# A different order in the second half of each head's slot, and the low part of score tile 3 made by VectorE instead of GpSimd, in an attention and mixture-of-experts kernel

### What does this kernel compute?

```python
mod = (silu(c) @ wmod).reshape(B, 6, 1, D)         # sa, ca, ga, sb, cb, gb; ga and gb pushed away from 0
h = layernorm(x) * (1 + ca) + sa                   # x: 8 x 1024 x 256
x = x + ga * attn(h)                               # 16 heads of width 64
h = layernorm(x) * (1 + cb) + sb
x = x + gb * ffn(h)                                # 8 experts, each takes its 512 best tokens

# attn
proj = einsum('bpv,havn->bhapn', h, w_qkv)         # q, k, v
attn = softmax(q @ k.T / 8)                        # 1024 x 1024 per head
out  = (attn @ v).transpose(0, 2, 1, 3).reshape(B, P, H * N) @ w_o
```

### What was edited?

On TensorE `scores(g, 5)` moves ahead of `max_tile(g + 1, 5)`, and `max_tile(g + 1, 6)` moves ahead of the values. On ScalarE the exponential and the high part of tile 5 no longer stand behind `norm_high(…, 1)`. On VectorE `reduce_max(g + 1, 6)` moves ahead of `value_low`, and the low part of tile 3 of each head stands between `reduce_max(g + 1, 4)` and `collect(g - 1, 2)`. On GpSimd that tile is left out, `scale_pair` 2 and 3 stand behind tiles 4 and 5 and no longer both behind tile 4, and `norm_low` is spread over other tiles. The waits for low parts count on two semaphores, one for each engine.

```diff
+    DVE_LOW = 3
...
+        def low_by_dve(n):
+            g, j = divmod(n, NQ)
+            return j % 2 == 1 if g == G - 1 else j == DVE_LOW
+
+        low_no = {}
+        for n in range(G * NQ):
+            low_no[n] = sum(1 for m in low_no if low_by_dve(m) == low_by_dve(n)) + 1 if n < NQ else None
+        for n in range(NQ, G * NQ):
+            g, j = divmod(n, NQ)
+            if g < G - 1:
+                low_no[n] = low_no[j] + g * (1 if low_by_dve(n) else NQ - 1)
+            else:
+                low_no[n] = (g if low_by_dve(n) else g * (NQ - 1)) + j // 2 + 1
...
# GpSimd
-                    if g + 1 < G or j % 2 == 0:
+                    if not low_by_dve(g * NQ + j):
                         low(g * NQ + j)
...
-                    if g > 0 and j == 4:
-                        scale_pair(g - 1, 2)
-                        scale_pair(g - 1, 3)
-                    if next_norm(g) and j == 4:
-                        norm_low(next_norm(g), 0)
-                        norm_low(next_norm(g), 1)
-                    if next_norm(g) and j in (5, 6):
-                        norm_low(next_norm(g), j - 3)
+                    if g > 0 and j in (4, 5):
+                        scale_pair(g - 1, j - 2)
+                    if next_norm(g) and j in (4, 5):
+                        norm_low(next_norm(g), j - 4)
+                    if next_norm(g) and j == 7:
+                        norm_low(next_norm(g), 2)
+                        norm_low(next_norm(g), 3)
...
# ScalarE
             def exp_tile(n):
                 act.wait_ge(st_mm, n + 1)
-                j = n - (G - 1) * NQ
...
-                elif n >= RB:
-                    act.wait_ge(plo_ok, n - RB + 1)
+                if n >= RB:
+                    act.wait_ge(plo_odd if low_by_dve(n - RB) else plo_ok, low_no[n - RB])
...
+                exp_tile(n + 5)
+                phi_tile(n + 5)
                 if next_norm(g):
                     norm_high(next_norm(g), 1)
-                exp_tile(n + 5)
-                phi_tile(n + 5)
...
# VectorE
-            def low_odd(j):
-                n = (G - 1) * NQ + j
+            def low_odd(g, j):
+                n = g * NQ + j
...
                 if more:
                     reduce_max(g + 1, 4)
+                low_odd(g, DVE_LOW)
                 if g > 0:
                     collect(g - 1, 2)
...
+                if more:
+                    reduce_max(g + 1, 6)
                 if values_first(g):
                     value_low(*values_first(g))
...
                 if more:
-                    reduce_max(g + 1, 6)
                     reduce_max(g + 1, 7)
...
# TensorE, weighted(g, p)
-                        if q == 0 and not last:
-                            pe.wait_ge(plo_ok, n + kb + 1)
...
+                        if q == 0:
+                            pe.wait_ge(plo_odd if low_by_dve(n + kb) else plo_ok, low_no[n + kb])
...
# TensorE, slot
+                scores(g, 5)
                 if more:
                     max_tile(g + 1, 5)
                 if g > 0:
                     weighted(g - 1, 3)
                 if next_norm(g):
                     turn_norm(next_norm(g), 1)
-                scores(g, 5)
+                if more:
+                    max_tile(g + 1, 6)
                 if values_first(g):
                     values(*values_first(g))
                 if next_norm(g):
                     turn_norm(next_norm(g), 2)
-                if more:
-                    max_tile(g + 1, 6)
                 scores(g, 6)
```

More of the change, by code:

```diff
@@ L992, in _ @@
                 if not more:
-                    low_odd(1)
+                    low_odd(g, 1)
                 if g > 0:
@@ L1005, in _ @@
                     lows(g + 2, 1)
-                if not more:
-                    low_odd(3)
                 if more:
                     reduce_max(g + 1, 4)
+                low_odd(g, DVE_LOW)
                 if g > 0:
@@ L1026, in _ @@
                 if not more:
-                    low_odd(5)
+                    low_odd(g, 5)
                 if more:
-                    reduce_max(g + 1, 6)
                     reduce_max(g + 1, 7)
@@ L1037, in _ @@
                 if not more:
-                    low_odd(7)
+                    low_odd(g, 7)
                 if more:
```

### What does the profiler show before the change?

The page is one execution under the profiler, slowest core; times in us unless marked ns, Lnnn a source line. Parts: engine busy times, 40 slices in busy tenths (PEclk is TensorE's granted clock), DMA queues, the critical chain, the costliest instruction groups (busy, mean ns, idle before and its releaser), DMA issues. The chain is left out here.

```text
span 3978.6 us, 77240 instructions
## 1 busy us (share of the span) xinstructions
PE 3468.1 (87%) x30155; PEld 2211.5 (56%) x30155; DVE 2289.9 (58%) x4535; ACT 2682.1 (67%) x2939; POOL 2855.1 (72%) x2134
## 2 busy tenths in 40 slices
PE   4888999999999999999999999999999999983687
PEld 2455555555555555555555655555555555552566
DVE  4555556555555565555555565555655556546564
ACT  2777777777777677776777777776776777760354
POOL 1687768887697768886797778886887768760464
PEclk7999999999999999999999999999999999995898
DMA  4211121211111121211112211212121111103253
GB/s 94 62 38 46 39 56 42 55 45 49 38 49 49 46 55 40 56 45 50 41 44 55 51 48 37 59 45 53 44 54 45 37 39 48 50 26 72 61 128 76
DMA packets 244243, 205.48 MB, mean 52 GB/s; under 512 B 65952, under 2 KB 238504, under 8 KB 243888
## 3 DMA queue, kind: packets, MB, share of 16 engines
q1 hardware_dynamic: 236208, 187.94, 18.8%
q0 software_dynamic: 7680, 12.72, 1.6%
HBM read 75.96 MB, written 23.39 MB: 25 GB/s over the span
## 5 line engine op out<-in xcount | busy, mean ns | idle before, releaser
L536 POOL TENSOR_TENSOR p_lo<-prob,p_hi 128x1024 f16<-128x1024 f32 x1020 | 2169.8, 2130 | 789.6 <-ACT p_hi L686 782.5
L680 ACT ACTIVATE prob<-st_ps,exp_scale 128x1024 f32<-128x1024 f32 x1024 | 1136.6, 1110 | 699.4 <-PE st_ps L1168 699.2
L823 DVE TENSOR_REDUCE row_max<-max_ps 128x1 f32<-128x512 f32 x2048 | 1305.2, 683 | 372.3 <-PE max_ps L1146 327.3
L686 ACT ACTIVATE p_hi<-prob 128x1024 f16<-128x1024 f32 x1024 | 1082.9, 1058 | 67.6 <-ACT prob L680 1.9
L1146 PE MATMUL max_ps<-k_hl,q_hh 128*128 128x512 f16 x2048 | 660.1, 384 | 287.0 <-DVE row_max L823 270.3
L1168 PE MATMUL st_ps<-q_lc,k_h 128*128 128x512 f16 x2048 | 637.7, 394 | 6.7 <-ACT q_lc L645 6.1
L1193 PE MATMUL pv_ps<-v_all,p_hi 128*128 128x129 f16 x8144 | 629.3, 220 | 9.0 <-DVE pv_inv L837 6.1
L1161 PE MATMUL st_ps<-q_hh,k_hl 128*128 128x512 f16 x2048 | 632.4, 391 | 0.0
L1193 PEld LDWEIGHTS pv_ps<-v_all,p_hi 128*128 128x128 f16 x8144 | 501.0, 98 | 132.8 <-DVE pv_inv L837 43.5
L1146 PEld LDWEIGHTS max_ps<-k_hl,q_hh 128*128 128x128 f16 x2048 | 199.5, 98 | 591.0 <-DVE row_max L823 429.6
L1202 PE MATMUL pv_ps<-v_all,p_lo 128*128 128x65 f16 x8144 | 413.3, 193 | 0.5 <-DVE p_lo L853 0.4
(11 more groups left out here) (258 smaller groups left out, 3390.8 us busy)
## 6 DMA issues: line engine op xcount, KB each, us to landing
q_hh<-qk_hi SPq DMA_DIRECT2D x512, 64.0 KB, 2.0
k_hl<-qk_hi SPq DMA_DIRECT2D x256, 64.0 KB, 1.9
k_h<-qk_hi SPq DMA_DIRECT2D x256, 64.0 KB, 2.0
k_hl<-qk_lo SPq DMA_DIRECT2D x256, 64.0 KB, 2.0
q_lc<-qk_lo SPq DMA_DIRECT2D x256, 64.0 KB, 2.1
w_sb<-in_L_ffn_w_dram SPq DMA_DIRECT2D x16, 1024.0 KB, 6.4
w<-w_dram SPq DMA_DIRECT2D x126, 128.0 KB, 2.3
xin<-in_L_attn_inputs_dram SPq DMA_DIRECT2D x8, 1024.0 KB, 6.2
```

The source lines that it names most:

```text
L536: nc.gpsimd.tensor_tensor(p_lo[:, n % RP, :], prob[:, n % RB, :], p_hi[:, n % RP, :], ALU.subtract).then_inc(plo_ok, 1)
L680: nc.scalar.activation(prob[:, n % RB, :], st_ps[n % 2][:], ACT.Exp, scale=exp_scale[:, 0:1]).then_inc(exp_ok, 1)
L686: nc.scalar.activation(p_hi[:, n % RP, :], prob[:, n % RB, :], ACT.Copy).then_inc(phi_ok, 1)
L823: nc.vector.tensor_reduce(row_max[:, i, h:h + 1], max_ps[:, half_cols(h)], AX.X, ALU.max).then_inc(max_red, 1)
```

### How long did it take before?

| | |
|---|---|
| measured time, median of 3 (lowest, highest) | 3973.91 us (3961.49, 3978.27) |
| time of the profiled execution | 3980.32 us |
| its span | 3978.6 us |
| mean granted TensorE clock | 0.946 |
| busy: TensorE (PE) | 3468.1 us, 87% |
| busy: GpSimd (POOL) | 2855.1 us, 72% |
| busy: ScalarE (ACT) | 2682.1 us, 67% |
| busy: VectorE (DVE) | 2289.9 us, 58% |

### What was expected?

TensorE was taken as the limit, losing mostly waits for VectorE's row maxima. About 2.0 us a slot go and 0.5 to 0.9 return, 140 to 190 us over 127 slots; 150 taken: 3825 us, between 3750 and 3925.

### What happened to the run time?

Run time went down by 5.8%.

The change made the kernel faster: 3746.25 us (3743.45 to 3748.56) against 3976.09 us of the kernel before, ratio 0.942, interval 0.939 to 0.946, or 230 us less.

What follows compares the result with a forecast made beforehand.

Steps and rivals of the forecast that it cites:

- TensorE as the limit: In the slots TensorE is the limit, losing mostly its wait for VectorE's row maxima: 157.0 us in 2000 us.
- What the order removes: Reduction of tile 6 runs ahead of the values' low part, removing the wait at the last maximum tile; about 2.0 us go.
- What the low part on VectorE adds: 1.225 us on VectorE ahead of the third collect: new wait of some 1.1 us; 0.5 to 0.9 us a slot back.
- The rival that the prediction named: VectorE falls behind every slot, later reductions hold TensorE up by more than 2.1 us; about 4020 us; chance of slower 0.07.
- GpSimd off the path: GpSimd loses 2.13 us of work a slot, which lies off the path.
- Scores 5 ahead of maximum tile 5: On TensorE, scores 5 made earlier keep it at work while VectorE reduces tile 4, and feed ScalarE sooner.
- The sum: About 2.0 us go, 0.5 to 0.9 come back: 1.1 to 1.5 us a slot, 127 slots, 140 to 190 us.
- a phase that might shift: Something taken off the 140 to 190 us for a shifting phase and slots with short values chains; 150 us taken.

### Why was the prediction right in direction and too small?

**The main cause of the measured gain is the new order on TensorE and VectorE, which took away TensorE's long wait ahead of the last row-maximum tile (1.79 us in the slot shown) and, with it, the half-clock stretches that followed the wait in about every second slot (136.5 us in 2000 us before, none after).** With the order alone, and GpSimd still making all low parts, the kernel took 3628 us, 356 us less than before (ratio 0.911, interval 0.909 to 0.913). VectorE making the low part of tile 3 gave about 118 us of that back.

**TensorE as the limit: right.** The prediction held that TensorE bounds the slots and loses mostly its waits for VectorE's reductions, 157.0 us in a window of 2000 us. After the change that wait is not among those listed, and with the order alone TensorE was busy for 1932 of the 2000 us.

**What the order removes: the step that failed, by its size.** The prediction took off the wait alone, about 2.0 us a slot. With the order alone the kernel gained 356 us in 127 slots, 2.8 us a slot. The missing term is TensorE's clock, which the prediction put at nothing. In the kernel before, TensorE idled for 1.79 us, and the stretch from 1469.9 us that followed ran at a granted clock of 0.50, the 1.2 GHz level: a pair of 512-column matmuls took 1.06 us and not 0.59. From 1000 to 3000 us there were 36 such stretches, 136.5 us in all, and each had a wait of 1.79 us or more ahead of it; with the order alone 5 were left, 17.1 us in all, and after the whole change none. The mean granted clock of the window was 0.97 before and 1.00 after.

That the wait caused it was shown by a kernel in which 12 useless matmuls filled the wait, while the order and the release stayed as they were: 6 stretches were left, 20.5 us in all, and it took 87 us less (ratio 0.979, interval 0.977 to 0.981), or 0.68 us a slot. The few stretches that were left there and with the order alone have no wait over 0.8 us ahead of them, so they have another cause, which stays open. The Trainium skill, TensorE: Matmul & The Clock Gate, section "HAM oscillation — how this bites in real kernels", describes longer waits in a loop that send the engine back to half rate in every round, and puts the penalty at half of the throttled time. By that rule, the trace agrees in part: filling the wait took the time at half clock from 1.86 to 0.27 us a slot, half of the difference is an estimated 0.80 us, and 0.68 us were measured; but here the wait was 1.79 us, and a stretch at half clock followed it in about every second slot, not in each.

The page before showed a sign of it: the mean of a 128x512 matmul of line 1168 was 394 ns, and after the change it is 380 ns; the f32 matmuls of the output projection, which come soon behind the long wait, fell from a mean of 443 to 397 ns in the window.

The other 2.1 of the 2.8 us are not simply the 2.0 us of the prediction. With the order alone TensorE's idle time fell by 1.5 us a slot (2.35 to 0.83), since other waits, for turned heads and for values, are left; its busy time fell by 1.3 us (24.96 to 23.67), which is more than the 0.68 us of the clock. A part of this rest is that a matmul that is waited for stands alone and takes 0.39 us, so two take 0.78 us, where a pair back to back takes 0.59; no run separates this part.

**What the low part on VectorE adds: right in mechanism, at the upper edge of its range or just above in size.** The prediction had a new wait of about 1.1 us where about 0.6 us were lost, 0.5 to 0.9 us a slot, because 1.22 us on VectorE stand just ahead of the collect that the fourth weighted pass waits for. The trace after shows this wait, 68 times in 78.9 slots, 0.96 us each and 65.6 us in all, 0.83 us a slot; without the low part on VectorE it is absent, and the kernel is 118 us faster, 0.93 us a slot. With the old order and the low part on VectorE the kernel took 4148 us, 164 us more than before: this half of the change is a loss in either order. The rival that the prediction named, VectorE falling behind so that every later reduction holds TensorE up (about 4020 us), did not come: no wait for row maxima is in the list after the change.

**GpSimd off the path: right.** The prediction gave nothing for the work that GpSimd loses. With the new order and all eight low parts on GpSimd, in the shortest slots measured, TensorE waited for them for 5.0 us in 2000. The work it lost was counted too high, though: with seven low parts on GpSimd its busy time over the whole span was 2702.1 us against 2850.0 us, which is 1.2 us less in each of 127 slots and not 2.13, for the reason in the last section.

**Scores 5 ahead of maximum tile 5: mis-sized.** The prediction used this move as a filler for small waits and gave it no gain of its own. Made alone it took the kernel to 3710 us (268 us less); the other move alone, maximum tile 6 and its reduction ahead of the values, took it to 3734 us (250 us less); both without VectorE's low part to 3628 us (356 us less). Their gains add up to 518 us and not to 356, since both shorten the same wait: each by itself does so far enough that the window's clock is 0.99, with 6 or 7 stretches at half clock, and neither the wait nor the clock can be gained twice. Early scores 5 let ScalarE finish exponential 5 before the values arrive, which shortens the chain from the other end: with this move alone the wait ahead of the last maximum tile fell from 1.79 to 0.95 us.

**The sum.** The order gave 356 us and the low part on VectorE took back 118, which leaves 238 us; the 230 us measured for the whole change were taken against a median of the kernel before that was 7.5 us lower. The prediction had 140 to 190 us, and then took off some more for a phase that might shift, without a row for it; the measured gain lies 40 us above the upper end.

**What stays open.** That the 0.93 us a slot of the low part on VectorE are the wait ahead of the collect rests on traces, and not on a run that moves the low part elsewhere without harm. Between the window rows of the two kernels, TensorE's idle time rises from 0.83 to 1.64 us a slot, about as much as the wait ahead of the collect (0.83 us), its busy time hardly at all (23.67 to 23.72 us), and no wait of TensorE for GpSimd's low parts is listed. A kernel with the low part behind the reduction of tile 6 took 3933 us and met a different obstacle, so it gives no price for the place alone. It is also open why only about half of the 1.79 us waits were followed by a stretch at half clock.

### What carries over to other kernels?

Where TensorE's granted clock is below 1.00 in a steady stretch, look at what follows its longest wait. A wait that recurs there can cost, beyond its own length, the matmuls behind it at half clock: here 0.68 us a slot on average, on top of waits of 2.0 us. Filling the wait with useless matmuls is a cheap way to price this part by itself. Before moving work from an engine that is not the limit to one that is relied on for releases, ask what stands right behind it in that engine's list: 1.22 us on a VectorE that was 58% busy cost TensorE about 0.9 us a slot. And a change of several moves is worth splitting, since one half of this one gave back a third of what the other half gained (118 of 356 us).

### What did the hardware show that was not expected?

In these traces VectorE's subtraction of two SBUF tensors (the low part of tile 3) and GpSimd's hardly overlap: the one that starts first runs at its own speed, and the other is held. In the kernel after, VectorE started 0.09 us ahead, and GpSimd's instruction lasted 3.12 us and not 2.13 (59 of its 553 low parts in the window took over 2.3 us):

```profile
1573.68 1.22 DVE L863 TENSOR_TENSOR p_lo<-prob,p_hi 128x1024 f16<-128x1024 f32 x1
1573.77 3.12 POOL L552 TENSOR_TENSOR p_lo<-prob,p_hi 128x1024 f16<-128x1024 f32 x1 [2.84 <-ACT p_hi L696]
```

With the low part later in VectorE's list GpSimd was first, and VectorE's instruction took 2.74 us and not 1.22, as the median of its 74 low parts (2.736 us) shows too; that kernel took 3933 us, 186 us more than the change as made:

```profile
L863 DVE TENSOR_TENSOR p_lo<-prob,p_hi x74: 1214/2736/4195, 1015.0 to 2977.8; 128x1024 f16<-128x1024 f32 x74
```

The Trainium skill, SBUF — State Buffer, section "Who interferes with whom", says that a VectorE instruction with two SBUF inputs contends with a GpSimd instruction that reads SBUF, and that the shared pair of ports is an exclusive lock. By that rule, the traces of these two subtractions agree in both directions: 3.12 us is 2.13 plus most of VectorE's 1.22, and 2.74 us is the 1.66 us that GpSimd's instruction still had to run plus about 1.1. Moving work between these two engines frees less than the busy times say: 1.2 us a slot on GpSimd and not 2.13.

Not every instruction of GpSimd held VectorE back. In the kernel after, its normalisation of a row was, by the profile, still running for 0.62 us of VectorE's low part, which took its usual 1.22 us; GpSimd's ends are rough in the profile, so this is a sign only:

```profile
1471.47 2.43 POOL L572 TENSOR_SCALAR xin<-xin,mean,rstd 128x256 f32<-128x256 f32 x2
...
1473.28 1.22 DVE L863 TENSOR_TENSOR p_lo<-prob,p_hi 128x1024 f16<-128x1024 f32 x1
```
